# Attention's value products in fp32r: probabilities and values split into high and low parts, the low parts of the probabilities made on GpSimd

## The edit

The value product of a unit becomes two fp32r products, value columns times the high part of the probabilities and times the low part. The value columns hold the high and the low parts of the values side by side (128 columns at most; the first piece needs a third product for the low parts of a head, on 66 columns). ScalarE exponentiates every piece twice, once into fp32r (`ph`, a ring of three) and once into float32 (`pf`, a ring of four); GpSimd subtracts the one from the other into `pl`, but for the first nine units of the first layer, where VectorE does. The pieces are walked from the last to the first. The sums are transposed back 128 rows wide instead of 72, and VectorE adds the sums of the low and high values before the division. Values are split by VectorE and spread by five fp32r products instead of ten float32 ones. GpSimd's other work in the attention is cut into steps at planned slots; in the second and third layer only the first expert's weights are split there, those of the others behind it. In the float32 code before, VX columns, `vsrc` and `spreadr` did not exist.

```diff
                 def softmax(u):
-                    i = u % NPC
+                    i = piece_of(u)
                     act.wait_ge(t_ready, UL * l + u + 1)
-                    if u >= 4:
-                        act.wait_ge(pv_done, UL * l + u - 3)
+                    if u >= RP:                      # RP = 3
+                        act.wait_ge(pv_done, UL * l + u - RP + 1)
...
-                        a.activation(pT[u % 4][r, :], bank(2 + u % 2)[r, :], ACT.Exp).then_inc(p_ready, 1)
+                        a.activation(ph[u % RP][r, :], bank(2 + u % 2)[r, :], ACT.Exp)
+                        a.activation(pf[u % 4][r, :], bank(2 + u % 2)[r, :], ACT.Exp).then_inc(p_ready, 1)
...
+        def low_on_pool(l, u):
+            return l or u > 8
...
+            def prob_low(l, u):
+                pool.wait_ge(p_ready, UL * l + u + 1)
+                r = slice(0, PIECES[piece_of(u)][1])
+                g.tensor_tensor(out=pl[u % RP][r, :], in0=pf[u % 4][r, :], in1=ph[u % RP][r, :].bitcast(f32),
+                                op=ALU.subtract).then_inc(low_pool, 1)
...
                 def values(u):
-                    pe.wait_ge(p_ready, UL * l + u + 1)
+                    pe.wait_ge(*lows_done(l, u))
...
-                    mm(bank(4 + p)[0:PH * VC, :], vx[b % 2][r, i, p, :, :].rearrange("r h c -> r (h c)"), pT[u % 4][r, :],
-                       start=(i == 0), stop=(i == NPC - 1)).then_inc(pv_done, 1)
+                    mm(dst, vals, ph[u % RP][r, :], start=(i == NPC - 1), stop=False)
+                    if i == 0:
+                        mm(bank(4 + p)[0:66, :], vx[b % 2][r, p, VX_LOW:VX_LOW + 66], ph[u % RP][r, :], start=False, stop=False)
+                    mm(dst, vals, pl[u % RP][r, :], start=False, stop=(i == 0)).then_inc(pv_done, 1)
...
                 def spread_values(b):
-                    for i in range(4):
-                        ins = mm(dst[:, i * P:(i + 1) * P], spreadp[:, at:at + P], vall[:, l, b * D:(b + 1) * D],
+                    for i in range(NPC):
+                        ins = mm(dst[:, SPREAD_AT[i]:SPREAD_AT[i] + 2 * VH * n], spreadr[:, at:at + P],
+                                 vsrc[:, h:h + n].rearrange("k h p c -> k (h p c)"), start=True, stop=True)
...
                 def turn_sums(bp):
-                        ins = nc.tensor.transpose(bank(4 + p)[:, t * w:(t + 1) * w], act_out[p][r, t * P:(t + 1) * P],
-                                                  ident[r, r])
+                        ins = nc.tensor.transpose(bank(4 + p)[:, t * P:(t + 1) * P], act_out[p][:, t * P:(t + 1) * P],
+                                                  ident[:])
...
             for l in range(3):
-                for e in range(f.U):
-                    split(f, e)
-                for b in range(NB):
-                    enter(f.index, b)
+                attention(l)                # the steps planned at slots, prob_low(l, u) first in each
+                if l:
+                    split(f, 1)
+                enter(f.index, 3)
+                if l == 2:
+                    split(f, 2)
```

More of the change, by code:

```diff
@@ L17 @@
 VC = HD + 1
+VH = 2 * HD + 1
 NP = 2
@@ L23 @@
 KPW = 2 * GW + GAP
+FIRST_HEAD = [start // KC for start, width in PIECES]
+HEADS_IN = [(start + width - 1) // KC - start // KC + 1 for start, width in PIECES]
+SPREAD_AT = [2 * VH * sum(HEADS_IN[:i]) for i in range(NPC)]
+VX_AT = [0, 281, 341, 170, 34]
+VX_COLS = [P, 66, 77, 111, P]
+VX_LOW, VX_WIDE = 162, 418
+RP = 3
 UB = NP * NPC
@@ L134, in build @@
         wraw = late_part(3072)
+        aw_at = place_at[0]
         aw = late_part(11 * P)
+        vx_at = place_at[0]
+        late_part(3 * VX_WIDE)
+        vx1_at = aw_at + 4 * P
+        vx = [w3late[:, vx_at:vx_at + 2 * VX_WIDE].rearrange("r (p n) -> r p n", p=NP),
+              w3late[:, vx1_at:2 * (vx_at + 2 * VX_WIDE) - vx1_at].rearrange("r (p n) -> r p n", p=NP)[:, :, 0:VX_WIDE]]
+        vsrc = w3late[0:KC, aw_at:aw_at + H * VH].rearrange("k (h p c) -> k h p c", h=PH, p=NP)
+        spreadr = late_part(3 * KC, w3late)[0:KC, :]
         wqh = late_part(3 * P, w3late)
@@ L173, in build @@
         m2u = shared[:, 6016:6016 + TB * KC // 4].bitcast(u8).rearrange("p (t k) -> p t k", k=KC)
-        pT = [shared[:, s * S:(s + 1) * S] for s in range(4)]
+        pf = [shared[:, s * S:(s + 1) * S] for s in range(4)]
         onorm = shared[:, 8 * S:9 * S]
@@ L183, in build @@
         wl = sb("wl", [P, 3072], f32r)
+        ph = [wh[:, 1536 + s * S:1536 + (s + 1) * S] for s in range(RP)]
+        pl = [wl[:, 1536 + s * S:1536 + (s + 1) * S] for s in range(RP)]
         kf = wraw[:, 2560:2560 + B * KC]
@@ L488, in build, with pool_plan, piece_of, lows_done @@
         APLAN = [attention_plan(l) for l in range(3)]
+        def pool_plan(l):
+            plan = {}
+            for b in range(B - 1):
+                at = PRO + UB * b + (16 if l == 1 else 17)
+                place(plan, at, ("root", b))
+                place(plan, at + 1, ("center", b))
+                place(plan, at + (1 if b == 2 else 2), ("scale", b))
+                if l == 0:
+                    place(plan, at + (2 if b == 2 else 3), ("again", b))
+            if l == 0:
+                for b in range(B):
+                    place(plan, PRO + 1 + b, ("bo", b))
+                place(plan, PRO + 5, ("context", 0))
+                for e, at in enumerate((34, 39, 42)):
+                    place(plan, at, ("hi", e))
+                    place(plan, at, ("lo", e))
+            else:
+                place(plan, PRO + 3, ("hi", 0))
+                place(plan, PRO + 5, ("lo", 0))
+            return plan
+        PPLAN = [pool_plan(l) for l in range(3)]
+        def piece_of(u):
+            return NPC - 1 - u % NPC
+        def low_on_pool(l, u):
+            return l or u > 8
+        lows_pool = sum(bool(low_on_pool(l, u)) for l in range(3) for u in range(UL))
+        lows_dve = 3 * UL - lows_pool
+        def lows_done(l, u):
+            on_pool = low_on_pool(l, u)
+            n = sum(bool(low_on_pool(m, w)) == bool(on_pool) for m in range(l + 1) for w in range(UL) if (m, w) <= (l, u))
+            return (low_pool if on_pool else low_dve), n
         LEFT = {0: ("back", 3), 3: ("x", 2), 9: ("x", 3)}
@@ L688, in feed @@
                 early = 0 if f.route is None else 2
-                for e in range(f.U, 2 * f.U):
+                first = 1 if f.route == 1 else f.U
+                for e in range(f.U, f.U + first):
                     load_weights(f, e)
@@ L698, in feed @@
                         spread_routes(f, b)
+                for e in range(f.U + first, 2 * f.U):
+                    load_weights(f, e)
                 for e in range(f.U, f.E):
@@ L826, in _ @@
             g.memset(spreadp, 0.0)
+            g.memset(w3late[:, vx_at:vx_at + 3 * VX_WIDE].bitcast(f32), 0.0)
             g.memset(tops[:], 0.0)
@@ L868, in head_rows @@
                         ins = g.tensor_copy(kst[96:P, b, :, at:at + GW], spread_heads[:, :, s, :])
[L869 to L872, removed]
                 ins.then_inc(consts, 1)
+                pool.wait_ge(consts, 2)
             def rsqrt(dst, var, v, h, t, half):
@@ L889, in enter, with enter_center, enter_scale, again @@
                 rsqrt(rstd[:, c], mv[:, c, 1], vpe[:, c], nhv[:, c], rtmp[:, c], nhalf[:, c])
+            def enter_center(n, b):
+                st.link(g.tensor_tensor(out=xn[:, tiles(b), :], in0=x[:, tiles(b), :], in1=bcast(mv[:, tiles(b), 0], D, 2),
+                                        op=ALU.subtract))
+            def enter_scale(n, b):
+                g.tensor_tensor(out=xn[:, tiles(b), :], in0=xn[:, tiles(b), :], in1=bcast(rstd[:, tiles(b)], D, 2),
+                                op=ALU.mult).then_inc(xn_ready, 1)
+            def again(b):
+                c = tiles(b)
+                st.link(g.tensor_tensor(vpe[:, c], mv[:, c, 1], rstd[:, c], ALU.mult))
+                st.link(g.tensor_tensor(vpe[:, c], vpe[:, c], rstd[:, c], ALU.mult))
+                rsqrt(rstd2[:, c], vpe[:, c], vpe[:, c], nhv[:, c], rtmp[:, c], nhalf[:, c])
+            def enter_again(b):
+                again(b)
+                g.tensor_copy(rstd2[:, tiles(b)], rstd2[:, tiles(b)]).then_inc(r2_ready, 1)
+            def enter(n, b):
+                c = tiles(b)
+                enter_root(n, b)
                 if n == 7:
                     g.tensor_copy(rstd2[:, c], rstd[:, c]).then_inc(r2_ready, 1)
[L893 to L896, removed]
                 if n == 6:
-                    again()
+                    again(b)
                     st.link(g.tensor_tensor(rstd[:, c], rstd[:, c], rstd2[:, c], ALU.mult))
-                dst = xn[:, c, :]
                 if n == 7:
@@ L908, in enter @@
                     return
[L909 to L911 removed]
+                enter_center(n, b)
+                enter_scale(n, b)
                 if n == 1:
[L913 to L914 removed]
+                    enter_again(b)
             def mask_keys(l, b):
```

(122 more changed lines are left out.)

54 lines of the change are left out of this document (23 added, 31 removed).

## The computation

```python
q = split_heads(queries @ Wq + bq)          # 4 x 16 x 512 x 8
k = split_heads(keys @ Wk + bk)             # 4 x 16 x  77 x 8
v = split_heads(values @ Wv + bv)
scores = einsum('bhqd,bhkd->bhqk', q, k) / sqrt(HD)
scores = where(mask, -1e15, scores)
attn = softmax(scores)
ctx = einsum('bhqk,bhkd->bhqd', attn, v)
...
return ctx @ Wo + bo                        # float32 throughout
```

## The kernel as it stood

| what | value |
|---|---|
| time, median of 3 runs | 1569.83 us |
| lowest and highest | 1568.11, 1574.49 us |
| span of the profiled execution | 1565.0 us |
| PE busy | 1385.4 us, 89% |
| DVE busy | 1015.1 us, 65% |
| ACT busy | 855.8 us, 55% |
| POOL busy | 535.6 us, 34% |
| L2253, the value product, PE | 125.5 us busy in 240 records, two to a product |

### Its profile

The page is one execution under the profiler, slowest core; times in us unless marked ns, Lnnn a source line. Parts: engine busy times, 40 slices in busy tenths (PEclk is TensorE's granted clock), DMA queues, the critical chain, the costliest instruction groups (busy, mean ns, idle before and its releaser), DMA issues.

```text
span 1565.0 us, 21899 instructions
## 1 busy us (share of the span) xinstructions
PE 1385.4 (89%) x7201; PEld 1094.3 (70%) x7201; DVE 1015.1 (65%) x2067; ACT 855.8 (55%) x1607; POOL 535.6 (34%) x833
## 2 busy tenths in 40 slices
PE   4889898798999999889999997779999989885993
PEld 3655666454888888655578886568888878765993
DVE  4535688755676666845466776567777878755673
ACT  2434676355555555434577775456666656543662
POOL 7533241513053324331202103242333343332564
PEclk9789899899999999989999999889999999986997
DMA  5130241122622323311113100120000000133973
GB/s 156 32 93 2 68 135 68 41 81 82 176 100 102 106 97 121 101 41 62 42 41 122 54 1 1 58 104 1 1 5 12 1 16 1 39 139 101 381 274 88
DMA packets 67423, 123.13 MB, mean 79 GB/s; under 512 B 8297, under 2 KB 43937, under 8 KB 66032
## 3 DMA queue, kind: packets, MB, share of 16 engines
q1 hardware_dynamic: 40639, 104.83, 19.8%
q10 hardware_dynamic: 24176, 12.44, 2.9%
q0 software_dynamic: 2496, 4.47, 0.8%
HBM read 82.61 MB, written 29.16 MB: 71 GB/s over the span
## 4 chain that ended last, share of the span: by engine, by line
PE 68%; DVE 13%; POOL 7%; issue 6%; ACT 3%; DMA 2%; SPq 0%; ACTq 0%; POOLq 0%; DVEq 0%
PE psum L2008 12%; PE psum L2010 11%; PE psum L2009 11%; PE psum L2253 5%; PE psum L2393 4%; PE psum L2395 4%; PE psum L2394 4%; PE psum L2488 3%; PE psum L2206 2%; PE psum L2207 2%; POOL slots_dram L960 2%; PE psum L2033 1%; POOL rstd L879 1%; PE psum L2237 1%; DVE topneg L1685 1%
## 5 line engine op out<-in xcount | busy, mean ns | idle before, releaser
L1811 DVE TENSOR_TENSOR hhl<-psum,hhl 128x512 fp32r<-128x512 f32 x336 | 230.1, 687 | 83.5 <-ACT hhl L1275 81.4
L1275 ACT ACTIVATE hhl<-psum 128x512 fp32r<-128x512 f32 x336 | 199.3, 594 | 3.4 <-DVE psum L1807 3.2
L2008 PE MATMUL psum<-xh,wl 128*128 128x512 f32 x464 | 190.0, 409 | 3.2 <-DVE hhl L1811 2.5
L2009 PE MATMUL psum<-xl,wh 128*128 128x512 f32 x464 | 185.0, 399 | 0.0
L2010 PE MATMUL psum<-xh,wh 128*128 128x512 f32 x464 | 184.7, 398 | 0.0
L1052 POOL TENSOR_SCALAR shared<-shared,xstat 128x589 f32<-128x589 f32 x128 | 97.4, 762 | 224.4 <-DVE xstat L1903 223.6
L1265 ACT ACTIVATE psum<-psum 128x512 f32<-128x512 f32 x208 | 121.6, 585 | 67.9 <-PE psum L2010 66.7
L1347 ACT ACTIVATE hhl<-psum 128x512 fp32r<-128x512 f32 (+1 forms) x160 | 95.3, 596 | 109.0 <-PE psum L2488 106.9
L1807 DVE TENSOR_TENSOR psum<-act_out,psum 128x512 f32<-128x512 f32 x128 | 89.0, 696 | 85.5 <-PE psum L2010 78.6
L1685 DVE TENSOR_REDUCE topneg<-psum 128x8 f32<-128x616 f32 x96 | 76.1, 797 | 104.5 <-PE psum L2207 103.8
L1263 ACT ACTIVATE act_out<-psum 128x512 f32<-128x512 f32 x128 | 76.5, 599 | 122.1 <-PE psum L2010 121.6
(11 more groups left out here) (394 smaller groups left out, 3580.4 us busy)
## 6 DMA issues: line engine op xcount, KB each, us to landing
w3late<-w_dram SPq DMA_DIRECT2D x24, 768.0 KB
abkb<-w_dram SPq DMA_DIRECT2D x18, 768.0 KB
w_dram<-shared SPq DMA_DIRECT2D x16, 768.0 KB, 5.8
shared<-comb_dram SPq DMA_DIRECT2D x10, 1024.0 KB, 4.6
slots_dram<-late ACTq DMA_DIRECT2D x1, 9792.0 KB, 36.6
shared<-comb_dram SPq DMA_DIRECT2D x24, 256.0 KB
late<-in_f_dram SPq DMA_DIRECT2D x8, 768.0 KB, 5.5
shared<-in_f_dram SPq DMA_DIRECT2D x8, 768.0 KB, 7.9
```

Of the source, the lines that this page charges most:

```text
L1275: a.activation(hh[k % 4], h_bank(f, k), ACT.Copy).then_inc(f.hh_done, 1)
L1811: v.tensor_tensor(hl[k % 4], h_bank(f, k), hh[k % 4].bitcast(f32), ALU.subtract).then_inc(f.h_ready, 1)
L2008: mm(dst, ll, rh, start=start, stop=False)
L2009: mm(dst, lh, rl, start=False, stop=False)
```

## On the chip

Slower: a run takes 4.2% more time than it did.

The changed kernel is slower: 1638.05 us median (1634.24 to 1641.07) against 1568.97 us for the kernel before, measured beside it. The ratio is 1.0422, with a 95% interval of 1.0386 to 1.0459, so about 69 us are lost. The profiled execution spans 1639.3 us, 74.3 us more than that of before.

The account below looks back on a forecast made before the run. TensorE was taken to bound the three attentions, busy 244 of 259 us. From 1569.8 us, 21 less for attentions at about 238 us and 2 more for late weight splits gave about 1551 us, 8 times in 10 between 1528 and 1574.

Parts of the forecast that it names:

- TensorE's work falls by some 50 us: In the three attentions: value products 61 us against 103, cheaper spreading of values and wider transposes leave TensorE about 194 us.
- Three engines then want 185 to 200 us of the same stretch: In the three attentions: TensorE about 194 us of work, ScalarE about 200, GpSimd about 185.
- the attentions come to about 238 us: Estimated time of the three attentions together after the change, instead of 259 us.
- the 194 of its work: TensorE's predicted work in the three attentions after the change, down from 244 us busy by some 50 us.
- The forecast's own rows: GpSimd in the attentions: busy 59 us before, plus 111 subtractions at 1.04 us, 116 us; forecast about 185.
- The nets themselves, the fourth layer and the clock stay as they are: Outside the attentions the forecast counted no change but 2 us for late weight splits, and an unchanged clock.
- A second exponential adds 72 us or a little more to ScalarE: In the attentions: one more exponential of 0.6 us for each unit, bringing ScalarE from 126 to about 200 us.
- Weight splits moved behind them cost 2 us at the start of two nets: Weight splits moved behind the attentions were to add 2 us to the kernel, at the start of two nets.
- The strongest way to the other side: GpSimd at 2.2 us a unit instead of 1.7, TensorE waiting nearly every slot: about 1580 us; slower had chance 0.14.

## Afterwards

### Why the prediction was wrong

The forecast was 1551 us, faster by 19; measured were 1638 us, slower by 69. Point by point:

- **"TensorE's work falls by some 50 us."** Right in direction, 10 us too much. With the subtractions alone left out, and TensorE's list of products unchanged, TensorE is busy 207.3 us in the three attentions, where the kernel before has 246.9: 39.6 us less. But even then it stands idle 38 us of these stretches instead of 15, so only 16.8 us of the 39.6 reach the time of the attentions.
- **"Three engines then want 185 to 200 us of the same stretch; I estimate that the attentions come to about 238 us."** This is the step that failed: what the chain exponential, subtraction, product makes TensorE wait. The 238 leaves TensorE 44 us beside the 194 of its work. The attentions came to 315.9 us, 109 more than the 207.3 that the same products take without the subtractions: 65 us of idle time and 43 us of longer busy time at a lower clock. The sums of work were fair, ScalarE 178 us instead of 200 and GpSimd 204 instead of 185. (The forecast's own rows give 59 + 116 = 175 us for GpSimd and not 185, and with the 1.28 us that the same subtraction took in the weight splits of the kernel before they give about 200.) The prediction names the chain, the three tiles and TensorE's list in order, but follows no unit through them; the 238 is a guess that no row leads to. Transposed scores, two exponentials, subtraction and product follow one another for each unit, and TensorE's and GpSimd's lists are both in order. When GpSimd is in a normalization or a weight split, the low part comes late and everything behind the product in TensorE's list comes late too: in one case the subtraction began 2.4 us after its exponential was done and TensorE stood 2.01 us. TensorE's idle time grew from 15 to 65 us; without the subtractions it is 38. It waited 26 times for a low part, 27.8 us in all.
- **The main cause is the subtraction between exponential and product, nearly all of it on GpSimd.** Without it the kernel takes 1571.8 us, ratio to before 1.0008 (0.9996 to 1.0021): 66 of the 69 us. With it on half of the columns, 0.73 us instead of 1.28, the kernel takes 1600.6 us. The loss follows the length of this operation in the chain and not GpSimd's total work. What part the rest of the chain's order has in the price was not tried: in TensorE's list a unit's value products stand only two units behind its scores, the product with the high part waits for the low part too although it doesn't read it, and the ring has three tiles.
- **"The nets themselves, the fourth layer and the clock stay as they are."** The clock did not. In the attentions it fell from 0.93, 1.00 and 1.00 to 0.77, 0.86 and 0.87. Of the 70.6 us between the attentions with and without the subtractions (315.9 and 245.3), TensorE's idle time accounts for 27 and its longer busy time for the same products, 250.7 against 207.3 us, for 43, which goes with the lower clock. That is no proof that a high clock would give back 43 us: with two useless products ahead of each score product the clock rose to 0.88, 0.94 and 0.98 and the time stayed at 1639.6 us. How much of the loss the clock causes and how much it only fills stays open.
- **"A second exponential adds 72 us or a little more to ScalarE"**, as a competitor for the bound. Most of the work came (178 against 119 us in these stretches), but it is nearly free by itself: leaving it out where the subtractions were gone too changed 1571.8 to 1568.4 us. In the chain with the subtraction it costs more; leaving it out there gave 28 us, of which a part, by an estimate at 0.6 us for each us of subtraction some 16 us, belongs to a subtraction that had got shorter in that run (1.04 instead of 1.28 us).
- **"Weight splits moved behind them cost 2 us at the start of two nets."** Too small. Outside the attentions the profiled kernel loses 20 us, whatever their cause: 4.5 between the first and the second, 4.2 between the second and the third, 11.4 behind the third. This loss doesn't come from the subtractions, since the kernel without them has as much of it (9.9, -0.9 and 10.6 us), where it gives back the 16.8 us gained inside. A 4.6 us wait for VectorE's split of the values ahead of the second attention is one part. Behind the third, 5.6 us lie in the fourth layer, which takes 371.9 us from its first to its last transpose of probabilities instead of 366.3, at a clock of 0.96 instead of 0.99, though the diff changes nothing of that work; the rest is in the third net and the way into the fourth layer. Why that stretch has the lower clock wasn't tried.
- **The strongest way to the other side** came near the mechanism: GpSimd's operations one behind the other and TensorE waiting for the low part, at 2.2 us a unit and 1580 us, "slower" with a chance of 0.14. It was mis-sized: 315.9 us over 120 units are 2.6 us a unit, the half-speed clock among them. It also has GpSimd work without a pause and TensorE wait in nearly every slot. GpSimd stood 92 us in the attentions before its subtractions until ScalarE was done, and TensorE waited for a low part in 26 of 120 units, up to 3.5 us at once.

VectorE was no easy way out either: with every other subtraction moved there, at 0.69 us each, the kernel still took 1627.6 us, TensorE waited 26.2 us for the half left on GpSimd, hardly less than for all of them (27.8), and 17.4 us instead of 12.3 for VectorE's row maxima.

### What to carry to other kernels

When a change takes work off the bounding engine and puts an operation of another engine between two steps of its chain, follow one unit through the chain and count what stands in front of the new operation in that engine's list; sums of busy time say only that it could fit. 39.6 us saved on TensorE bought 69 us of loss because each product had to wait for a step of a helper engine with other duties, and without that step more than half of the saving still became idle time. A cheap test before any tuning is to leave the helper's operation out, keep everything else, and see what the kernel could be at best: here 1571.8 us, no better than before, so faster subtractions alone could hardly have paid. And take the price of the new operation from the row of the same operation: the trace of before had this subtraction at 1.28 us beside the 1.04 us that was used.

### What the runs showed of the hardware

- A two-operand subtraction of 128x512 on GpSimd took 1.28 us with the operands from two tiles, 1.04 us with both from the same tile, and 0.73 us for 256 columns of two tiles, so some 0.18 us would be fixed if the rest grows with the columns (twice 0.73 less 1.28, an estimate). VectorE took 0.69 us for the full size, a ratio of 1.84. The Trainium skill, "GPSIMD Engine Reference", section "Elementwise — side-by-side cycle accounting", has a ratio of 1.96 for an addition of 2048 elements and ties GpSimd's cost to two inputs read in turns; the ratio here, at 512, is near it.
- TensorE's clock fell from 0.96 to 0.50 behind a break of 2.01 us in a stretch where it had been busy 3.99 of 6 us, and stayed there through 6 us of nearly unbroken work. Some 15 us later breaks of 2.49 and 2.33 us, in stretches where it was busy 3.93 and 3.04 of 6 us, left it at 1.00: the length of a break alone doesn't tell what the clock does. Work of no use ahead of each score product raised the clock of the third attention from 0.87 to 0.98, at no cost in time.
